# Cross-attention layer: attention outputs packed and divided through transfers, a chunk's tail moved one phase on

## The chip, the cores and the metric

One core of a Trainium2 chip runs the whole kernel. The metric is device time in microseconds for one execution; lower is better. The core's engines are TensorE (PE: matrix products, with PEld for its weight loads), VectorE (DVE), ScalarE (ACT), GpSimd (POOL) and SyncE (SP), which here only issues transfers. Each runs its own list of instructions in order, and semaphores order them against one another. A DMA is also issued from an engine's list, and what stands behind its wait in that list waits too.

## The reference

A cross-attention layer with a feed-forward part, in float32. x has 4 batches of 1024 rows of 256, the context 4 batches of 77 rows of 256; there are 16 heads of 16.

```
q = layernorm(x) @ Wq.T ;  k, v = split(layernorm(ctx) @ Wkv.T)
p = softmax(q k^T / 4)                    # per head, over the 77 context rows
x = x + (p v, heads side by side) @ Wo.T + bo
x = x + silu(x @ W1.T + b1) @ W2.T + b2   # 256 -> 1024 -> 256
```

## The kernel before, in words

The 4096 rows of x are cut into 8 chunks of 512 (two for each batch). Accuracy is kept by splitting every operand of a product into a high part that PE multiplies at its fast float32 rate and a low remainder, and doing three products: high by high, high by low, low by high. ScalarE usually makes the high part of a PSUM tile and VectorE the low one.

A chunk is worked on in pieces spread over phases, and in phase c (the "core" chunk) several chunks are under way. `phases` calls `part1` and `part2` of each engine for phases 0 to 9, phases 2 to 5 in a hardware loop; the texts number the phases by their core chunk. In the code `core` is c, `down` c-2, `up` c-1, `nxt` and `front` c+1, and `tail` is c again in part 2.

- Part 1 of PE holds the second feed-forward layer of chunk c-2, eight "down tiles" of 12 matmuls (`down_tile`, L886), into two banks C and D, one for each half of the rows; between them the 8 pair scores of chunk c (`pair_scores`, L910), transposed so that the 77 context rows lie on partitions, and three of four "values" tiles (`values`, L841). Each values tile holds four heads, 32 partitions a head: 16 rows of p v and 16 equal rows of the sums of p, since half of the columns of `v_ones` are ones. ScalarE takes the exponentials in between (L463).
- Part 2 holds the fourth values tile, the transposes of the normalised next chunk (`turn_x`) and its query projection (`project_q`, L742), the first feed-forward layer of chunk c-1 in eight "up tiles" of 6 matmuls (`up_tile`, L827; ScalarE's Silu at L483 empties the bank), and four "scores" of the next chunk (L756), whose row maxima VectorE finds (`find_max`, L549). `turn_max` and `turned_max` (L555) turn the maxima, and SP copies them to `q_stack` (L267), from which the pair scores subtract them.
- In the same part 2 the attention output of chunk c is finished. VectorE has copied the four values tiles to `o_raw` (`save_o`, L611). PE turns them in two blocks of 8 transposes (`turn_o`), VectorE takes 4 reciprocals of the sums (L673) and 4 multiplications (L675), PE turns the result back in 8 transposes, ScalarE and VectorE split it (L499, L692), `project_o` (L856, 24 matmuls) multiplies by Wo, VectorE adds x (`add_o`, L623), PE turns the new x (x2) in 8 transposes (`turn_x2`), and ScalarE and VectorE split that for the first layer (L449, L629). All transposes share one line, L716. The first chunk's projection and x2 are done in part 1 of phase 1 instead.

VectorE also splits the Silu outputs in four steps, `split_h` 0 to 3, each a copy (L602) and a subtraction (L604) over two tiles; the texts call them splits 0 to 3. Splits 0 to 2 lie in part 2 and split 3 in part 1 of the next phase. A down tile f needs split f // 2. VectorE adds the second layer to x2 (L655), and POOL adds the vectors bo (L321) and b2 (L375), computes the 1/sqrt of the layer norm (L313, L315) and prepares the keys of a new batch (L332, L337) in phases 1, 3 and 5.

SP copies the query's parts into `q_stack` in twelve transfers per chunk (L259), loads the chunk after next into `xs` once x2 of the current chunk is there (L265), and stores the output (L242). The order of all this is written out by hand in each engine's `part1` and `part2`. Phases 8 and 9 have no core chunk: they hold the rest of the feed-forward layers of chunks 6 and 7.

Of the kernel before, what the change touches and what calls it, by code (L numbers as in the profile page):

```python
# [24 lines left out]
P = 128  # L25
# [32 lines left out]

def upto(c, n, k=0):

    i, u = c
    return i * (2 * n) + (n * u + k)


def build(nc, x, ctx_in, wqT, wkvT, woT, w1T, w2T, params, bo_d, b2_d, out):
# [4 lines left out]
    with es:  # L70
# [3 lines left out]
        def sem(name):  # L74
            return es.enter_context(nc.semaphore(name))


# [21 lines left out]
        v_ones = sb("v_ones", [NK, H, 2, HD])  # L99
# [14 lines left out]
        neg_max_t = sb("neg_max_t", [H, C], F32R)  # L114
# [3 lines left out]
        o_nat = xn  # L118
        x2 = [sb(f"x2_{u}", [P, QT, D]) for u in range(2)]
# [6 lines left out]
        k_rows_v = k_rows[:, :, :].rearrange("p (t g) n -> p t g n", t=KT)  # L126

# [30 lines left out]
            y_ps y_ready""".split()  # L158
        S = {n: sem(n) for n in names}
        x_loaded = [sem(f"x_loaded_{u}") for u in range(2)]  # L160
        out_stored = [sem(f"out_stored_{u}") for u in range(2)]
# [5 lines left out]

        def f32(ap):
            return ap.bitcast(F32)
# [19 lines left out]
        def maxima_at(front, place):  # L189


            if front is None:
                return ()
            if second(front):
                return {"start": (0,), "half divided": (1,), "divided": (2,), "turned": (3,)}.get(place, ())
            return {"turned": (0,), "projected": (1,), "residual": (2,), "end": (3,)}.get(place, ())

        def phases(eng, part1, part2):


            def phase(c, p=None):

                core = c if p is None or p < NC else None
                down = step(c, -2) if p is None or p >= 2 else None
                nxt = step(c, 1) if p is None or p + 1 < NC else None
                up = step(c, -1) if p is None or 1 <= p <= NC else None
                part1(core, down, nxt)
                part2(core, nxt, up, c[1] == 1)
# [10 lines left out]
        def _(sp):  # L219
# [8 lines left out]
            def part1(core, down, nxt):  # L228
                if second(core):
                    sp.wait_ge(S["x2_ready"], upto(FIRST, 2, 2))  # L230
                    sp.dma_start(xs[0][:], x_d[2]).then_inc(x_loaded[0], 16)
# [12 lines left out]
            def part2(tail, front, up, new_batch):  # L244
                if front is None:
# [15 lines left out]
                i, u = step(front, 1)  # L261
                if tail is not None and not first(tail) and not (isinstance(i, int) and i * 2 + u >= NC):

                    sp.wait_ge(S["x2_ready"], upto(tail, 2, 2))
                    sp.dma_start(xs[u][:], x_d[i * 2 + u]).then_inc(x_loaded[u], 16)  # L265
                sp.wait_ge(S["mt_ready"], upto(front, 1, 1))
                sp.dma_start(f32(q_stack[3:P:8, :, :]), f32(neg_max_t[:]).unsqueeze(1).broadcast_to([H, NP, C])  # L267
# [9 lines left out]
        def _(pool):  # L277
# [80 lines left out]
            def part1(core, down, nxt):  # L358
# [11 lines left out]
            def part2(tail, front, up, new_batch):  # L370
                if tail is not None:

                    _, u = tail
                    pool.wait_ge(S["x2t_ps"], upto(tail, KT, KT))
# [6 lines left out]
        def _(act):  # L381
# [9 lines left out]
            def place_values(b):  # L391

                act.activation(v_ones[:, :, 0, :],
# [13 lines left out]


# [37 lines left out]
            def turned_x2(c):  # L446
                for k in range(KT):
                    act.wait_ge(S["x2t_ps"], upto(c, KT, k + 1))
                    act.activation(x2t[0][:, k, :], BANK[AB[k]], ACT.Copy).then_inc(S["x2_hi_ready"], 1)  # L449

            def part1(core, down, nxt):
                if core is None:
                    return
# [4 lines left out]
                for g in range(NP):  # L458
# [6 lines left out]
                    if second(core) and g == 1:  # L465
                        turned_x2(FIRST)
# [3 lines left out]
            def part2(tail, front, up, new_batch):  # L470
# [14 lines left out]

                if front is not None and not second(front):
# [4 lines left out]
                silu(2)  # L491
# [4 lines left out]
                if tail is not None:  # L496
# [3 lines left out]
                silu(3, 4, 5, 6, 7)  # L500
                if tail is not None and not first(tail):
                    turned_x2(tail)
# [4 lines left out]
        def _(dve):  # L507
# [45 lines left out]
            def turned_max(c):  # L553
                dve.wait_ge(S["mt_ps"], upto(c, 1, 1))
                dve.tensor_copy(neg_max_t[:], TURNED[0][0:H, :]).then_inc(S["mt_ready"], 1)  # L555
# [56 lines left out]

            def add_o(c):
# [11 lines left out]

            def x2_lo(c):
# [5 lines left out]
            def part1(core, down, nxt):  # L632
                if second(core):
                    add_o(FIRST)
                    x2_lo(FIRST)
                if nxt is not None and not second(nxt):
                    stats_of(nxt)
                if down is not None:
                    split_h(down, 3)
                if nxt is not None and not second(nxt):  # L640
                    mean_var(nxt)
# [4 lines left out]
                if nxt is not None and not second(nxt):  # L646
                    normalise(nxt)
                save_o(core, 1)
                if down is not None:
                    _, u = down  # L650
                    dve.wait_ge(S["x2b_ready"], upto(down, 1, 1))
                    for s in range(2):
                        dve.wait_ge(S["y_ps"], upto(down, 2, s + 1))
                        y = x2[u][:, 2 * s:2 * s + 2, :]
                        dve.tensor_tensor(y, BANK[CD[s]].rearrange("p (q d) -> p q d", q=2), y, ALU.add  # L655
                                          ).then_inc(S["y_ready"], 1)

            def part2(tail, front, up, new_batch):
                def maxima(place):
                    for q in maxima_at(front, place):  # L660
                        find_max(front, q)

# [383 lines left out]
```

## Time and profile before

| what | us |
|---|---|
| median of 3 runs | 385.67 (385.22 to 386.44) |
| the profiled execution | 387.2 |
| its span, first to last instruction | 385.5 |
| PE busy | 368.9 (96%) |
| VectorE busy | 258.4 (67%) |
| ScalarE busy | 171.5 (44%) |
| GpSimd busy | 80.8 (21%) |

"Busy" is the time in which an engine had an instruction under way; matmuls are pipelined, so their single durations overlap, and the step from one to the next is read from the chain. The granted clock of TensorE over the run is 0.995 of full speed. Times in the rows count from the start of the span. "Releaser" is the instruction whose end let the waiting one go.

### The profile page before, as it was taken

To read this page: it belongs to the slowest core of one execution; us is meant where nothing else is said; L and a number is where in the kernel's file an instruction comes from. 1 tells how busy PE (TensorE), PEld (TensorE's weight loads), DVE (VectorE), ACT (ScalarE), POOL (GpSimd) and SP (SyncE) were. 2 spreads that over 40 slices of the span, in tenths; PEclk is the share of its full clock that TensorE was granted. 3 is DMA by queue.
4 is the path that set the end of the run, shared out by engine and by line. 5 is a ranking of instruction groups with operands and counts; after the bars stand their busy time and mean duration, and the time that the engine had idled before them with its cause. 6 is when DMAs were issued, how large, how long until landed. Compare 5 with 4: busy or idle time off the path is not lost.

```text
span 385.5 us, 6288 instructions
## 1 busy us (share of the span) xinstructions
PE 368.9 (96%) x2440; PEld 289.9 (75%) x2440; DVE 258.4 (67%) x443; ACT 171.5 (44%) x224; POOL 80.8 (21%) x71
## 2 busy tenths in 40 slices
PE   7878969999999999999999999999999999999996
PEld 7655447378857996688858986788768885789896
DVE  4882484578948887578948786688856991674251
ACT  3475515562564345542554345644545255431220
POOL 7389102600230023300330024200320020002000
PEclk9999998999999999999999999999999999999999
DMA  7763333026201640135201730144201520100101
GB/s 259 275 177 77 82 92 74 1 49 171 27 2 57 160 89 0 56 75 144 27 0 54 189 55 0 54 103 115 28 30 37 155 27 2 54 2 2 54 0 56
DMA packets 19365, 28.06 MB, mean 73 GB/s; under 512 B 2395, under 2 KB 11407, under 8 KB 19087
## 3 DMA queue, kind: packets, MB, share of 16 engines
q1 hardware_dynamic: 18048, 25.75, 25.4%
q10 hardware_dynamic: 1039, 1.37, 1.0%
q0 software_dynamic: 256, 0.63, 0.6%
q8 instruction: 15, 0.25, 0.3%
q14 instruction: 7, 0.06, 0.0%
HBM read 7.93 MB, written 4.19 MB: 31 GB/s over the span
## 4 chain that ended last, share of the span: by engine, by line
PE 80%; DVE 6%; DMA 5%; ACT 4%; SPq 2%; issue 1%; ACTq 0%
PE ps L886 23%; PE ps L827 22%; PE ps L841 8%; PE ps L716 7%; PE ps L856 7%; PE ps L742 5%; PE ps L910 5%; PE ps L756 3%; DMA x<-in_x 3%; DMA q_stack<-neg_max_t 2%; SPq L259 2%; ACT probs L463 2%; DVE xt_lo L692 1%; DVE neg_max L549 1%; DVE x2t_lo L629 1%
## 5 line engine op out<-in xcount | busy, mean ns | idle before, releaser
L463 ACT ACTIVATE probs<-ps 77x1024 f32<-77x1024 f32 x64 | 61.6, 1017 | 59.5 <-PE ps L910 59.4
L483 ACT ACTIVATE h_full<-ps,par 128x512 f32<-128x512 f32 x64 | 43.9, 688 | 83.8 <-PE ps L827 83.7
L886 PE MATMUL ps<-w_hi,h_hi 128*128 128x256 f32 x256 | 75.3, 294 | 0.1
L886 PE MATMUL ps<-w_lo,h_hi 128*128 128x256 f32 x256 | 72.0, 281 | 0.0
L886 PE MATMUL ps<-w_hi,h_lo 128*128 128x256 f32 x256 | 71.9, 281 | 0.0
L375 POOL TENSOR_TENSOR x<-x,b_row 128x1024 f32<-128x1024 f32 x8 | 20.4, 2552 | 215.8 <-PE ps L716 215.8
L886 PEld LDWEIGHTS ps<-w_hi,h_hi 128*128 128x128 f32 x256 | 48.1, 188 | 17.9 <-issue 17.5
L549 DVE TENSOR_REDUCE neg_max<-ps 128x8 fp32r<-128x616 f32 x64 | 48.0, 793 | 8.3 <-PE ps L756 8.1
L604 DVE TENSOR_TENSOR h_lo<-h_full,h_hi 128x1024 fp32r<-128x1024 f32 x32 | 51.7, 1615 | 1.1
L886 PEld LDWEIGHTS ps<-w_lo,h_hi 128*128 128x128 f32 x256 | 48.2, 188 | 0.0
L886 PEld LDWEIGHTS ps<-w_hi,h_lo 128*128 128x128 f32 x256 | 48.2, 188 | 0.0
L827 PE MATMUL ps<-x2t_hi,w_hi 128*128 128x512 f32 x128 | 41.9, 408 | 0.6 <-DVE x2t_lo L629 0.6
L827 PE MATMUL ps<-x2t_lo,w_hi 128*128 128x512 f32 x128 | 40.0, 394 | 0.0
L827 PE MATMUL ps<-x2t_hi,w_lo 128*128 128x512 f32 x128 | 40.0, 393 | 0.0
L611 DVE COPY o_raw<-ps 128x512 f32<-128x512 f32 x32 | 21.9, 686 | 25.1 <-PE ps L841 25.0
L655 DVE TENSOR_TENSOR x<-ps,x 128x512 f32<-128x512 f32 x16 | 11.0, 691 | 35.6 <-PE ps L886 35.5
L841 PE MATMUL ps<-probs,v_ones 77*32 77x512 f32 x256 | 34.1, 604 | 0.1
L827 PEld LDWEIGHTS ps<-x2t_lo,w_hi 128*128 128x128 f32 x128 | 24.1, 188 | 5.6
L827 PEld LDWEIGHTS ps<-x2t_hi,w_lo 128*128 128x128 f32 x128 | 24.0, 188 | 5.6
L602 DVE CAST h_hi<-h_full 128x1024 fp32r<-128x1024 f32 x32 | 22.7, 708 | 7.8 <-ACT h_full L483 7.2
L756 PE MATMUL ps<-k_diag,qt_hi 128*128 128x308 f32 x128 | 25.7, 315 | 1.0 <-DVE neg_max L549 0.9
L756 PEld LDWEIGHTS ps<-k_diag,qt_hi 128*128 128x128 f32 x128 | 20.7, 188 | 6.1 <-DVE neg_max L549 3.0
(91 smaller groups left out, 543.1 us busy)
## 6 DMA issues: line engine op xcount, KB each, us to landing
q_stack<-qt_hi SPq DMA_DIRECT2D x64, 128.0 KB, 2.6
x<-in_x SPq DMA_DIRECT2D x8, 512.0 KB, 3.8
q_stack<-qt_lo SPq DMA_DIRECT2D x32, 128.0 KB, 2.6
out<-x SPq DMA_DIRECT2D x7, 512.0 KB, 2.8
q_stack<-neg_max_t SPq DMA_DIRECT2D x8, 256.0 KB, 4.3
h_full<-in_w1T SPq DMA_DIRECT2D x1, 1024.0 KB, 9.3
h_full<-in_w2T SPq DMA_DIRECT2D x1, 1024.0 KB, 11.2
probs<-in_wkvT ACTq DMA_DIRECT2D x1, 512.0 KB, 5.9
```

Of the source, the lines that this page charges most:

```text
L463: act.activation(probs[0:NK, g % PTR, :, :], PAIR[g % 2][0:NK], ACT.Exp, scale=SCALE).then_inc(S["exp_ready"], 1)
L483: act.activation(h_full[:, f, :], BANK[CD[f % 2]], ACT.Silu, bias=par[:, B1 + f:B1 + f + 1]).then_inc(S["h_full_ready"], 1)
L549: dve.tensor_reduce(neg_max[:, q, :].rearrange("p (a h) -> p a h", a=2)[:, :, QPT * t:QPT * t + QPT], PAIR[t][:, :, 0:HPT // 2 * NK].rearr ...
L602: dve.tensor_copy(h[0][:, t, :], h_full[:, t, :]).then_inc(S["h_hi_ready"], 1)
L604: dve.tensor_tensor(h[1][:, t, :], h_full[:, t, :], f32(h[0][:, t, :]), ALU.subtract).then_inc(S["h_lo_ready"], 1)
L611: dve.tensor_copy(o_raw[:, j, :], BANK[AB[j % 2]]).then_inc(S["o_raw_ready"], 1)
L716: return pe.transpose(dst, src, f32(ident[0:n, 0:n]))
L756: last = pe.matmul(PAIR[t][:, a, 0:HPT // 2 * NK], qt[0][:, t, q * P:(q + 1) * P], k_diag[:, t, HPT // 2 * a:HPT // 2 * (a + 1), :], start ...
L827: last = pe.matmul(BANK[CD[f % 2]], w1[w][:, k, f * P:(f + 1) * P], x2t[a][:, k, :], start=(n == 0 and k == 0), stop=(n == 2 and k == KT - 1))
L841: last = pe.matmul(BANK[AB[j % 2]][32 * n:32 * n + 32, :], v_ones[:, 4 * j + n, :, :].rearrange("k e d -> k (e d)"), probs[0:NK, (2 * j + ...
L856: last = pe.matmul(BANK[AB[s]][:, q * D:(q + 1) * D], xt[a][:, k, (2 * s + q) * P:(2 * s + q + 1) * P], wo[w][:, k, :], start=(m == 0), st ...
L886: last = pe.matmul(BANK[CD[s]][:, q * D:(q + 1) * D], h[a][:, f, (2 * s + q) * P:(2 * s + q + 1) * P], w2[w][:, f, :], start=(f == 0 and q ...
```

## The change

For chunks 1 to 7 (chunk 0 keeps the old way) the turning of the attention output is replaced by transfers on SP's queue. `v_ones` now has the value columns and the ones alternating, so of each head's 32 rows the even ones are p v and the odd ones the sum. For each of two halves t of the 256 outputs (two saved tiles each):

- `gather_o`: per saved tile one transfer takes the sum row of its 4 heads to `sums`, as 32 partitions of 64 numbers, and one the 64 even rows to `o_all[t]`;
- `invert_sums`: VectorE takes one reciprocal over 64 x 64 numbers;
- `rows_of_inv`: two transfers put each inverse on rows, 16 rows of 512; `spread_inv`: one transfer repeats each row 8 times to 128 partitions, `inv_all[t]`;
- `scale_o`: VectorE multiplies the two 128 x 512 tiles, and the product is split (`o_hi` on ScalarE, `o_lo` on VectorE) already in the layout that `project_o` needs.

`o_all` and `inv_all` lie in tiles 6 and 7 of `h_full` and of the low part of h. ScalarE's Silu of tile 6 therefore stands behind `o_hi(0)`.

A chunk's projection, residual and x2 move to part 1 of the next phase, among the down tiles; the load of x moves there too, and POOL's addition of b2 to part 2 of the next phase. Splits 2 and 3 lie in part 1, split 1 at the end of part 2. `down_tile` waits for its half's own bank (the Silu of tile 6 or 7) in place of both.

```
# SP, part 1: x is loaded, then
+    if core is not None and not first(core):
+        gather_o(core, 0)
+        gather_o(core, 1)
     # ... the output store of chunk c-2
# SP, part 2
+    if tail is not None and not first(tail):
+        gather_o(tail, 2)
+        rows_of_inv(tail, 0)
+        gather_o(tail, 3)
+        spread_inv(tail, 0)
+        rows_of_inv(tail, 1)
     # ... then the query copies; behind the first four of them:
+        spread_inv(tail, 1)

+def gather_o(c, j):
+    t, part = j // 2, j % 2
+    sp.wait_ge(S["o_raw_ready"], upto(c, QT, j + 1))
+    sp.dma_start(sums[32 * part:32 * part + 32, t, :], o_raw[1:P:32, j, :])
+    sp.dma_start(o_all[t][HALF * part:HALF * part + HALF, :], o_raw[0:P:2, j, :])
+def rows_of_inv(c, t):
+    sp.wait_ge(S["inv_ready"], beyond_first(c, KT, t + 1))
+    for half in range(2):
+        sp.dma_start(inv_rows[H * t + half:H * t + H:2, :], inv[:, t, :])
+def spread_inv(c, t):
+    sp.wait_ge(inv_rows_loaded[t], beyond_first(c, 32, 32))
+    sp.dma_start(inv_all[t], inv_rows[H * t:H * t + H, :].unsqueeze(1).broadcast_to([H, HPT, C]))

# VectorE, part 1 (with a core chunk)
+    split_h(down, 2); add_o(prev); split_h(down, 3); x2_lo(prev)
     stats_of(nxt); save_o(core, 0)
+    mean_var(nxt)                       # from ahead of save_o(core, 0)
     normalise(nxt); save_o(core, 1)
     # the second layer's sums (add_y) of chunk c-2
+    invert_sums(core, 0)
# VectorE, part 2 (not the first chunk)
     # save_o 2 and 3 with turned_lo 0 and 1
     split_h(up, 0)
+    invert_sums(tail, 1)
     # queries_lo
+    find_max(front, 0); find_max(front, 1); scale_o(tail, 0)
+    find_max(front, 2); o_lo(tail, 0)
+    find_max(front, 3); turned_max(front)
+    scale_o(tail, 1); o_lo(tail, 1); split_h(up, 1)
# the last chunk, with no front: scale_o 0, o_lo 0, splits 1 and 2, scale_o 1, o_lo 1

# PE, part 1
     down_tile(0); down_tile(1)
+    project_o(prev)
     pair_scores(0); pair_scores(1)
     down_tile(2)
+    turn_x2(prev)
     down_tile(3); down_tile(4) # ... as before
# PE, part 2: turn_x 0, values 3, turn_x 1
+    up_tiles(0, 1); project_q(front); up_tiles(2, 3)
+    scores(front, 0); up_tiles(4); scores(front, 1); up_tiles(5)
+    scores(front, 2); up_tiles(6); scores(front, 3); up_tiles(7)
     turn_max(front)
# phase 1: pair scores 4 and 5 ahead of up tile 0, 6 and 7 ahead of up tile 1
# end of phase 0: +keep_busy(BANK["D"], 8) ahead of turn_max   (8 dummy transposes)
# phase 8: first halves of the down tiles, project_o, second halves with turn_x2 ahead of f = 3
```

## Rows read from the trace of the kernel before

**Rows 1.** Windows by phase: stretch, length, busy PE, PEld, DVE, ACT, POOL (counts), clock, DMA

```profile
57.10:97.98 40.88, 38.66 (x236) 28.78 (x237) 26.46 (x50) 19.49 (x27) 8.95 (x7) 0.96 0.29 71
...
183.47:226.07 42.60, 42.60 (x291) 33.81 (x290) 31.94 (x54) 20.43 (x27) 6.20 (x4) 1.00 0.26 68
...
330.20:359.61 29.41, 29.33 (x201) 26.84 (x202) 16.28 (x25) 8.74 (x13) 2.40 (x1) 1.00 0.06 19
```

**Rows 2.** Chain of waits, phase 4: start, length, what, instructions

```profile
183.47 4.27 PE ps L886 x36
...
204.57 0.87 PE ps L716 x8
205.44 1.39 PE ps L827 x6
...
214.72 2.88 PE ps L856 x24
...
218.97 0.57 PE ps L756 x4
...
225.19 0.88 PE ps L716 x8
```

**Rows 3.** Timeline of VectorE, phase 4: start, length, instruction, [idle before <-releaser]

```profile
183.95 3.30 DVE L604 TENSOR_TENSOR h_lo<-h_full,h_hi 128x1024 fp32r<-128x1024 f32 x1
...
201.81 0.68 DVE L611 COPY o_raw<-ps 128x512 f32<-128x512 f32 x1
...
205.04 0.26 DVE L673 RECIPROCAL rsum<-ps 128x16 f32<-128x16 f32 x1 [0.50 <-PE ps L716]
...
209.28 1.23 DVE L604 TENSOR_TENSOR h_lo<-h_full,h_hi 128x1024 fp32r<-128x1024 f32 x1
...
217.76 1.28 DVE L623 TENSOR_TENSOR x<-ps,x 128x512 f32<-128x512 f32 x2
...
221.26 1.50 DVE L549 TENSOR_REDUCE neg_max<-ps 128x8 fp32r<-128x616 f32 x2 [0.46 <-PE ps L756]
...
225.23 0.68 DVE L555 CAST neg_max_t<-ps 16x512 fp32r<-16x512 f32 x1 [0.50 <-PE ps L765]
```

**Rows 4.** DMA issues: line, count, KB each, median us to landing

```profile
q_stack<-qt_hi SPq DMA_DIRECT2D x64, 128.0 KB, 2.6
x<-in_x SPq DMA_DIRECT2D x8, 512.0 KB, 3.8
...
q_stack<-neg_max_t SPq DMA_DIRECT2D x8, 256.0 KB, 4.3
```

**Rows 5.** Timeline of SP's queue, phase 4 (issues)

```profile
211.24 5.25 SPq L259 DMA_DIRECT2D q_stack<-qt_hi  x8
```

**Rows 6.** Chain of waits, phase 1

```profile
57.11 4.60 PE ps L856 x24
...
70.43 0.90 issue
```

**Rows 7.** Windows, start of phase 1 (columns as above)

```profile
58.00:60.00 2.00, 2.00 (x11) 2.00 (x11) 0.00 (x0) 0.00 (x0) 0.00 (x0) 0.50 0.63 76
```

**Rows 8.** Timeline of GpSimd

```profile
183.56 2.61 POOL L375 TENSOR_TENSOR x<-x,b_row 128x1024 f32<-128x1024 f32 x1 [25.88 <-PE ps L716]
...
237.75 2.37 POOL L321 TENSOR_TENSOR x<-x,bo_row 128x1024 f32<-128x1024 f32 x1 [1.65 <-DVE xn L531]
240.09 2.42 POOL L332 TENSOR_TENSOR k_diag<-k_hi,head_mask 128x616 fp32r<-128x616 f32 x2
242.44 0.70 POOL L337 CAST k_stack<-k_rows 128x616 fp32r x1
...
347.96 2.40 POOL L375 TENSOR_TENSOR x<-x,b_row 128x1024 f32<-128x1024 f32 x1 [33.68 <-PE ps L716]
```

**Rows 9.** Timeline of VectorE beside GpSimd's last addition

```profile
348.25 1.29 DVE L629 TENSOR_TENSOR x2t_lo<-ps,x2t_hi 128x512 fp32r<-128x512 f32 x2 [1.32 <-ACT x2t_hi L449]
349.45 1.45 DVE L602 CAST h_hi<-h_full 128x1024 fp32r<-128x1024 f32 x1
```

More of the change, by code:

```diff
@@ L444, in _, with part1 @@
             place_values(0)
[L446 to L451, printed above, removed]
+            def part1(core, down, nxt, prev):
                 if core is None:
+                    turned_x2(prev)
                     return
@@ L495, in part2 @@
                     place_values(front[0])
-                if tail is not None:
+                if first(tail):
                     for k in range(KT):
@@ L649, in part1 @@
                 if down is not None:
[L650 to L656, printed above, removed]
+                    add_y(down, 0)
+                    add_y(down, 1)
+                if not first(core):
+                    invert_sums(core, 0)
             def part2(tail, front, up, new_batch):
-                def maxima(place):
-                    for q in maxima_at(front, place):
-                        find_max(front, q)
                 for k in range(KT):
@@ L678, in part2 @@
                         if q == 1:
-                            maxima("half divided")
-                maxima("divided")
+                            find_max(front, 1)
+                    find_max(front, 2)
+                    find_max(front, 3)
+                    turned_max(front)
+                    o_lo(tail, 0)
+                    o_lo(tail, 1)
+                    return
                 if up is not None:
                     split_h(up, 0)
-                if front is not None and not second(front):
+                if tail is not None:
+                    invert_sums(tail, 1)
@@ L687, in part2 @@
                     find_max(front, 3)
                     turned_max(front)
-                if tail is not None:
-                    for k in range(KT):
-                        dve.wait_ge(S["o_hi_ready"], upto(tail, KT, k + 1))
-                        dve.tensor_tensor(xt[1][:, k, :], BANK[AB[k]], f32(xt[0][:, k, :]), ALU.subtract
-                                          ).then_inc(S["o_lo_ready"], 1)
-                if first(tail):
-                    return
-                maxima("turned")
@@ L697, in part2 @@
[L697 to L706 removed]
+                if tail is not None and front is None:
+                    split_h(up, 1)
                     split_h(up, 2)
                 if tail is not None:
[L709 removed]
+                    scale_o(tail, 1)
+                    o_lo(tail, 1)
@@ L711, in _ @@
+                if up is not None and (tail is None or front is not None):
+                    split_h(up, 1)
             phases(dve, part1, part2)
@@ L868, in turn_x2, with part1 @@
                     last.then_inc(S["x2t_ps"], 1)
-            def part1(core, down, nxt):
+            def part1(core, down, nxt, prev):
+                late = prev is not None
                 def down_tile(f, halves=(0, 1)):
```

287 lines of the change are left out of this document (175 added, 112 removed).

## The prediction

> **What bounds the kernel now.** I read the busy time of the engines first (TensorE, called PE here, 96%, VectorE 67%, ScalarE 44%), then busy time phase by phase, then the chain of waits, and only then the other engines inside one phase. Phase 4 stands for the five in the middle, 2 to 6: it takes 42.60 us and PE is busy in all of it [rows 1], and the chain there is PE pieces end to end [rows 2]. So in the middle a microsecond of PE work removed is a microsecond won, unless a new wait takes it. Phase 4 runs from 183.47 to 226.07, and the reader is to see in the chain that no other engine stands in it, and in VectorE's timeline that its gaps are short where PE depends on it.
>
> **Term 1, transposes removed.** For chunks 1 to 7 PE no longer turns the four saved tiles (two blocks of 8 transposes) nor turns the divided result back (one block of 8). Each block is 0.87 us of the chain [rows 2]: 3 x 0.87 = 2.61 us a chunk, 7 x 2.61 = 18.3 us. Projection (2.88) and the x2 transposes (0.88) only move to the next phase's first part, behind the first two second-layer tiles. VectorE exchanges four reciprocals and four multiplications per chunk for two and two of other shapes, without gain or loss to PE except where PE waits for them (term 2). The multiplication has the shape of half of the 128x1024 subtraction at 1.23 us: 0.65 us [rows 3]. The reciprocal, 64 columns instead of 16, has no row: at least the 0.26 us of 16 columns, at most four times that, 1.04; I take 0.65, the middle.
>
> **The transfers that replace them.** The walk is in phase 4's times. Without the turned blocks and with the projection moved, PE does: first-layer tiles 0 and 1 (1.39 each) to 204.57 and 205.96, the query projection, as many columns as two of them, to 208.74, then scores (0.57) and first-layer tiles up to turn_max, which ends at 219.70 (its old end, 225.19, less 2.61 and 2.88) [rows 2]. On SP's queue eight query copies take 5.25 us to issue [rows 5], 0.65 each, and land after 2.6 us; the replicated maxima, 16 rows spread over 128 partitions as the inverses will be, land after 4.3 us [rows 4]. VectorE has the third saved tile ready about 203.1 (its old copy ends at 202.49 [rows 3], and the reciprocal now stands ahead of it). SP then issues two gathers to 204.4, two row copies of the first inverses to 205.7, two gathers to 207.0. The rows land at 205.7 + 2.6 = 208.3; the spread follows and lands at 212.6. VectorE wants it after its second maxima, about 215.4: 2.8 us of slack. The second half: its sums land about 209, the reciprocal is done at 209.7, rows issued by 211, the first four query copies by 213.6, the spread lands by 218.5; the multiplication comes after turned_max, about 221: 2.5 us of slack. The query copies end by 219, and the maxima need SP at 221: hidden. The moved load of x is issued when both halves of x2 are added, about 8.4 us into the next phase, and lands 3.8 us later [rows 4] at 12.3; the statistics then end just as the first values tile (13.8) is ready to be saved. The second saved tile is ready at 18.4, its sums by 21.7, the reciprocal is reached at 22.6: 0.9 us spare. Cover thinner than that is paid 1:1 by the query projection.
>
> **Term 2, new waits of PE at each phase boundary.** (a) VectorE's maxima run in step with PE, waiting 0.46 us in each quarter [rows 3]. A multiplication (0.65) after the second and a subtraction (0.65) after the third overrun by 0.2 each: turn_max is 0.4 late. (b) The projection needs both low halves: after turned_max (0.5 of wait and 0.7 [rows 3]) come the multiplication 0.65, a ScalarE copy, taken at the 0.68 of VectorE's copy of the same shape, and the subtraction 0.65, about 3.2 us after turn_max, against 2.85 us of second-layer tiles (8/12 of 4.27) that cover it: 0.3 to 0.4 late, taken as 0.3. (c) add_o (1.28 [rows 3]) stands behind splits 1 and 2 (1.9 each) on VectorE, so x2 is ready about 8.4 into the phase, when PE has passed pair scores and tile 2 at 8.1: 0.3 late. Sum 1.0 us. Bounds: 0, if VectorE's queue is as quick as its old gaps allow, and 2.0, with a 1.04 us reciprocal and each hop 0.2 us longer. Each down tile needs the low half that VectorE now makes one place later (splits 1 to 3): by this walk ready 0.5 us or more ahead. That each second-layer half waits for its own bank keeps the last Silu off this path; it would otherwise cost up to one Silu. Steady phases 2 to 6: 5 x (-2.61 + 1.0) = -8.0. The boundary into phase 7 repeats (b) and (c): +0.6.
>
> **Term 3, phase 1.** Before, it takes 40.88 us with PE busy 38.66 [rows 1]. Interleaving pair scores 4 and 5 ahead of first-layer tile 0 saves about 0.9 us, the wait in the chain at 70.43, where PE stood behind the exponentials [rows 6]. The two waits around the turned blocks, about 0.9, go. But no second-layer work lies under the new reciprocal: it waits for the sums gathered from the second saved tile (by the walk 71.9, then 0.5 of issue and 2.6: 75.0), ends 75.65, and holds back two saves and two subtractions (2.5), so the query projection starts at 78.2 where PE was free at 74.85. Then 2.78 of projection, six first-layer tiles at 1.39, four scores at 0.57, half a block of transposes for turn_max and the 0.4 of (a): the phase ends at 92.4 where the old one without its moved parts (3.74) would at 94.24: -1.8. The eight extra dummy transposes before phase 1 lie in an idle stretch; the clock then is at half, 0.50 (1.2 of 2.4 GHz), and the projection takes 4.60 instead of 2.88 us [rows 2, 6, 7]. If they keep it up, 1.7 us are won; if the new 3.3 us wait drops it once more, as much is lost. I take 0 between.
>
> **Term 4, the end.** From the last values tile to the last chunk's first layer: 29.41 us before, no wait to speak of [rows 1]. After, PE does 8 first-layer tiles (11.1), the second layer of chunk 6 (11.4), the projection (2.88) and 8 transposes (0.88). But here nothing else covers the inverse chain. Counted from the last values tile: the third saved tile is ready at 0.7, four issues, 2.6 and 4.3 follow, so the first spread lands at 10.2; multiplication, copy and subtraction end at 12.2, splits 1 and 2 at 16.1, the second multiplication, copy and subtraction at 18.1, split 3 at 20.1, so tiles 6 and 7 of the first half start at 20.1, where PE's work alone would have them at 15.5. Adding 1.4 for them, 2.88, 5.7 for the second half and 0.88 gives 31.0: +1.6. Bounds -2.6 (all waits hidden) and +4 (each hop 1 us longer).
>
> **Sum.** -1.8 - 8.0 + 0.6 + 1.6 = -7.6 (term 1 is inside them). The profiled execution took 387.2 us, its span 385.5: 1.7 outside. Span after 377.9, execution 379.6; the median of the runs, 385.67, is 1.5 below the profiled one, so 378.1 us.
>
> **A rule weighed.** VectorE's 128x1024 subtraction takes 3.30 us instead of 1.23 beside GpSimd's b2 addition (183.56 to 186.17) [rows 3, 8]; a cast from SBUF beside 347.96 to 350.36 takes 1.45, while a subtraction with one operand in PSUM beside the same addition takes 0.65 each [rows 8, 9]. The Trainium skill, SBUF — State Buffer, section Who interferes with whom, has that as an exclusive lock: a VectorE instruction with two SBUF inputs, or in a two-port mode, waits until GpSimd's ends, one with a single SBUF input outside those modes does not. The rows agree; by the rule the new reciprocals pass GpSimd freely, and the first rival falls.
>
> **Rivals.** *GpSimd's burst holds up the reciprocal (slower).* GpSimd's b2 addition now follows its bo addition and, in phases 1, 3 and 5, the key spread: 2.37 + 2.42 + 0.70 + 2.61 us in a row [rows 8], ending in phase 5 about 246.5 in old times, with the new reciprocal queued at 242.7 ahead of the saves. If that SBUF instruction waits like the cast, two phases lose 2.9 us each after 0.9 of slack and phase 1 (burst to 79.9, reciprocal at 80.5) 4.9: +10.7, 388.8 us. For it: the 1.45 us cast. Against: it could slip in between two GpSimd instructions, and then only the rest of one is lost. It decides the sign from 7.6 us on.
> *The inverse chain is late.* Gathers and row copies of 256-byte pieces might take 4.3 us like the maxima instead of 2.6. The first spread then lands 3.4 us later, 0.6 past its slack: multiplication, and behind it the third maxima and PE's scores, wait 0.6 x 6; the end loses 3.4, phase 1 1.7: +8.7, 386.8 us. Against: the 128 KB copies land in 2.6 us [rows 4].
> *Everything hides.* The boundary waits vanish (5.6 us) and the clock before phase 1 is kept (1.7): 370.8 us. For it: VectorE's subtraction at the boundary, 3.30 us [rows 3], no longer meets GpSimd, which my step in (c) credits at 1.9 for the whole split, but not beyond.
> *The moves win nothing* because PE waits as long as it turned: 2.6 us at every boundary is outside my bounds for (a) to (c) together: 385.7 us.
>
> **Chances.** Forecast (374.5 to 381.5) 0.57; everything hides 0.18; GpSimd's burst 0.08; inverse chain late 0.13, half of it on either side; nothing won 0.04. The range 369 to 385.5 leaves out GpSimd's burst, half of the late chain and tails of the second case. A difference under 0.3% (1.2 us) can't be told from none. Faster 0.82, same 0.05, slower 0.13.
>
> **What would show it.** Right: 168 PE instructions fewer on the transposing line, middle phases of about 41 us, PE waits under 0.5 us each on neg_max, xt_lo and x2, the slow 3.30 us subtractions gone. Wrong: VectorE's multiplication waiting for a transfer before the third maxima; the new reciprocal over 1 us or starting when GpSimd's burst ends; statistics waiting over 1 us for x; a fallen clock in phase 1 or the end; phases at 42.6.

## The result, and the profile after

The kernel after takes 374.24 us (median of 4 executions, 372.64 to 374.44), the kernel before beside it 385.58: a ratio of 0.969 [0.9664, 0.9716], 11.3 us won where 7.6 were forecast. The time lies inside the range, 0.3 us below the forecast's own range and 3.9 below the forecast itself. The two profiled spans differ by more, 385.5 to 370.9, 14.6 us, because the profiled execution of before was 1.6 us above its median and that of after 1.6 below; the ledger below is of the spans. Each of the two has the size of one fall of TensorE's granted clock: before's profiled execution has one at its first projection [rows 6, 7], and after's lacks the one at the end that most of the later profiled executions show.

Busy time by phase, after, in the form of [rows 1]; the first row shown is phase 2 without its last 0.4 us, the next three are phases 4, 5 and 6, the last is the stretch from the last values tile to the last chunk's first layer:

```profile
core 0: us, PE busy (x) PEld busy (x) DVE busy (x) ACT busy (x) POOL busy (x), PEclk, DMA share, GB/s
...
88.56:129.60 41.04, 39.81 (x260) 31.08 (x260) 29.02 (x49) 20.21 (x26) 5.94 (x4) 1.00 0.43 100
...
170.85:211.41 40.56, 40.32 (x266) 31.61 (x266) 29.10 (x49) 20.63 (x27) 5.93 (x4) 1.00 0.43 102
211.41:251.60 40.19, 40.15 (x265) 31.33 (x264) 29.01 (x49) 20.82 (x28) 8.96 (x7) 1.00 0.42 99
251.60:291.90 40.30, 40.26 (x267) 31.53 (x267) 29.02 (x49) 20.55 (x27) 5.93 (x4) 1.00 0.43 101
...
314.57:344.85 30.28, 27.30 (x177) 24.44 (x178) 15.29 (x21) 8.92 (x13) 2.39 (x1) 1.00 0.23 47
```

From the end of turn_max to the next, a middle phase went from 42.60 us [rows 1] to between 40.2 and 41.5, and PE is still busy in nearly all of it. Of the stretches shown only two have idle time worth a name: phase 2 (1.2 us) and the end (3.0 us). The chain of waits across the boundary into phase 4 answers to [rows 2]:

```profile
169.03 1.38 PE ps L914 x6
170.41 0.03 issue
170.45 0.41 PE ps L852 x4
170.85 0.21 issue
171.06 3.11 PE ps L975 x24
174.17 2.84 PE ps L943 x24
177.02 0.69 PE ps L1004 x4
177.71 1.61 PE ps L975 x12
179.32 0.87 PE ps L803 x8
```

The last first-layer tile (L914), turn_max (L852), two down tiles (L975), the projection (L943), two pair scores (L1004), a down tile and the x2 transposes (L803) follow one another with 0.2 us of idle time in all. VectorE in phase 4, answering to [rows 3]:

```profile
199.03 1.23 DVE L659 TENSOR_TENSOR h_lo<-h_full,h_hi 128x1024 fp32r<-128x1024 f32 x1
200.18 0.54 DVE L670 RECIPROCAL inv<-sums 64x64 f32<-64x64 f32 x1
...
205.41 1.50 DVE L604 TENSOR_REDUCE neg_max<-ps 128x8 fp32r<-128x616 f32 x2 [0.45 <-PE ps L843]
206.84 0.68 DVE L675 TENSOR_TENSOR o_raw<-h_full 128x512 f32<-128x512 f32 x1
207.44 1.50 DVE L604 TENSOR_REDUCE neg_max<-ps 128x8 fp32r<-128x616 f32 x2
208.85 0.68 DVE L694 TENSOR_TENSOR xt_lo<-o_raw,xt_hi 128x512 fp32r<-128x512 f32 x1
209.45 1.50 DVE L604 TENSOR_REDUCE neg_max<-ps 128x8 fp32r<-128x616 f32 x2
211.44 0.68 DVE L610 CAST max_inv<-ps 16x512 fp32r<-16x512 f32 x1 [0.50 <-PE ps L852]
```

The multiplication (L675) and the low half (L694) fill the gaps between the maxima exactly: none waits for a transfer, and of the maxima shown only the second (205.41) still wait for PE. The subtraction that took 3.30 us beside GpSimd's b2 addition [rows 3, 8] is 1.23 here (1.225 in the mean of 32).

What PE does wait for, in the waits of PE over the whole span (columns: total us, times, longest):

```profile
PE ps L975 <- DVE h_lo L659: 2.2, 1, 2.2
...
PE ps L1004 <- DMA q_stack<-max_inv: 1.8, 2, 1.2
PE ps L829 <- DVE xt_lo L591: 1.6, 2, 1.4
PE ps L943 <- DVE xt_lo L694: 1.2, 1, 1.2
```

The first row is the end, the second is the pair scores behind the copy of the maxima, the third mostly the query projection in phase 1 (1.41 us at 74.42), the last the first chunk's projection at 56.06. SP's queue in phase 4 shows where the second comes from; it answers to [rows 5] (L302 the query copies, L252 the spreads, L307 the maxima):

```profile
198.55 0.64 SPq L252 DMA_DIRECT2D h_full<-max_inv  x1
...
202.28 2.71 SPq L302 DMA_DIRECT2D q_stack<-qt_hi  x4
205.03 0.60 SPq L252 DMA_DIRECT2D h_lo<-max_inv  x1
205.68 4.41 SPq L302 DMA_DIRECT2D q_stack<-qt_hi  x4
210.12 2.56 SPq L302 DMA_DIRECT2D q_stack<-qt_lo  x4
212.81 0.61 SPq L307 DMA_DIRECT2D q_stack<-max_inv  x1
```

The four query copies right behind the second spread take 4.41 us to issue where the four ahead of it take 2.71. The turned maxima are ready at 212.11 (211.44 + 0.67), and SP comes to them 0.7 us later. They land 4.3 us after the issue, as before [rows 4]: about 217.1, and PE's pair scores start at 217.21. There is no slack left. In phase 2 SP starts its query copies 0.7 us later, counted back from the end of turn_max, and one of the last four takes 1.42 us; there PE pays:

```profile
91.28 0.61 SPq L307 DMA_DIRECT2D q_stack<-max_inv  x1
```

```profile
95.66 0.69 PE L1004 MATMUL ps<-q_stack,k_stack 64*77 64x512 f32 x4 [1.23 <-DMA q_stack<-max_inv]
```

The maxima are issued at 91.28, turn_max having ended at 88.56, and PE is idle 1.23 us for them. In phase 3, where one more of the copies takes 1.39 us, it is 0.55 us.

**Ledger of the spans.** Start of the run to the first projection: 57.11 to 56.06, -1.05 (it lay at 55.25 to 57.54 in the kernels that followed, so nothing of the change). Phase 1 without the moved parts: 37.14 to 32.50, -4.6, of which 1.5 is the projection at full clock (4.60 [rows 6] to 3.09). Five middle phases: -10.3. Phase 7's first part: +0.32. The end: 29.41 to 30.28, +0.87. Last chunk's two layers: +0.16. Sum -14.6.

### The profile page after: what moved, and what is told of

Same layout as the page of the kernel before. It is cut to its first block, busy times and chain, and to the rows that moved or that the text cites. A ratio compares the mean times of both kernels' runs of the same rounds, so it can differ in the third digit from the quotient of the medians.

```text
span 370.9 us, 6098 instructions
## 1 busy us (share of the span) xinstructions
PE 351.5 (95%) x2280; PEld 273.5 (74%) x2280; DVE 240.4 (65%) x415; ACT 172.6 (47%) x224; POOL 79.4 (21%) x71
## 4 chain that ended last, share of the span: by engine, by line
PE 66%; DVE 10%; SPq 9%; DMA 7%; ACT 5%; issue 2%; ACTq 0%; DVEq 0%
PE ps L975 23%; PE ps L914 16%; PE ps L928 8%; SPq L302 8%; PE ps L1004 5%; PE ps L803 4%; PE ps L943 4%; DMA q_stack<-max_inv 3%; DMA x<-in_x 3%; PE ps L829 3%; DVE neg_max L604 2%; PE ps L843 2%; DVE h_lo L659 2%; ACT probs L508 2%; ACT h_full L528 1%
## 5 line engine op out<-in xcount | busy, mean ns | idle before, releaser
L975 PE MATMUL ps<-w_hi,h_hi 128*128 128x256 f32 x256 | 75.8, 296 | 2.5 <-DVE h_lo L659 2.2
L975 PE MATMUL ps<-w_hi,h_lo 128*128 128x256 f32 x256 | 72.1, 282 | 0.0
L975 PE MATMUL ps<-w_lo,h_hi 128*128 128x256 f32 x256 | 72.0, 281 | 0.0
L528 ACT ACTIVATE h_full<-ps,par 128x512 f32<-128x512 f32 x64 | 43.5, 688 | 48.8 <-PE ps L914 48.7
L975 PEld LDWEIGHTS ps<-w_hi,h_hi 128*128 128x128 f32 x256 | 48.2, 188 | 20.9 <-issue 16.3
L975 PEld LDWEIGHTS ps<-w_lo,h_hi 128*128 128x128 f32 x256 | 48.2, 188 | 0.1
L975 PEld LDWEIGHTS ps<-w_hi,h_lo 128*128 128x128 f32 x256 | 48.2, 188 | 0.0
L914 PE MATMUL ps<-x2t_hi,w_hi 128*128 128x512 f32 x128 | 40.9, 401 | 0.7 <-ACT h_full L528 0.7
L353 POOL TENSOR_TENSOR var_eps<-mv,eps 128x4 f32<-128x4 f32 x8 | 1.8, 221 | 185.7 <-DVE mv L580 185.7
L914 PE MATMUL ps<-x2t_lo,w_hi 128*128 128x512 f32 x128 | 40.1, 394 | 0.0
L914 PE MATMUL ps<-x2t_hi,w_lo 128*128 128x512 f32 x128 | 40.0, 394 | 0.0
L659 DVE TENSOR_TENSOR h_lo<-h_full,h_hi 128x1024 fp32r<-128x1024 f32 x32 | 39.2, 1225 | 1.1
L415 POOL TENSOR_TENSOR x<-x,b_row 128x1024 f32<-128x1024 f32 x8 | 19.2, 2395 | 64.9 <-PE ps L803 64.9
L914 PEld LDWEIGHTS ps<-x2t_lo,w_hi 128*128 128x128 f32 x128 | 24.1, 188 | 5.6
L914 PEld LDWEIGHTS ps<-x2t_hi,w_lo 128*128 128x128 f32 x128 | 24.1, 188 | 5.6
```

What stands on the lines that cost most here:

```text
L415: pool.tensor_tensor(x2[u][:], x2[u][:], b2_row[:].unsqueeze(1).broadcast_to([P, QT, D]), ALU.add).then_inc(S["x2b_ready"], 1)
L528: act.activation(h_full[:, f, :], BANK[CD[f % 2]], ACT.Silu, bias=par[:, B1 + f:B1 + f + 1]).then_inc(S["h_full_ready"], 1)
L659: dve.tensor_tensor(h[1][:, t, :], h_full[:, t, :], f32(h[0][:, t, :]), ALU.subtract).then_inc(S["h_lo_ready"], 1)
L914: last = pe.matmul(BANK[CD[f % 2]], w1[w][:, k, f * P:(f + 1) * P], x2t[a][:, k, :], start=(n == 0 and k == 0), stop=(n == 2 and k == KT - 1))
L975: last = pe.matmul(BANK[CD[s]][:, q * D:(q + 1) * D], h[a][:, f, (2 * s + q) * P:(2 * s + q + 1) * P], w2[w][:, f, :], start=(f == 0 and q ...
```

## The experiments

Before was timed beside each group of runs at 384.77 to 385.31 us. Ratios are to before, with a 95% interval. The groups ran on three chips. The first holds after once more, the removed work put back, the copy on ScalarE's queue and the longer queue of SP; across groups the ratios compare best.

**After, once more.**

> The changed kernel once more, as the measure for the others of this call. Both theories: about 374.2 us, one execution in several 1.6 us faster when TensorE's clock does not fall at the projection of phase 1 (the profiled execution of after had it at full speed there, 3.09 us; before it took 4.60).

374.77 us, 0.9722 [0.9695, 0.9749], with the same waits (2.0 us for the maxima, twice). In this execution the granted clock fell at the end, behind PE's wait for the last chunk's low half (columns as above):

```profile
334.00:336.00 2.00, 1.51 (x10) 1.51 (x11) 0.44 (x1) 0.00 (x0) 0.00 (x0) 0.85 0.00 0
336.00:338.00 2.00, 2.00 (x12) 2.00 (x11) 0.69 (x1) 0.00 (x0) 0.00 (x0) 0.50 0.00 0
```

PE is busy in all of the second stretch and does 12 matmuls in 2 us, at 0.50 (1.2 of 2.4 GHz); the profiled execution of after did 20 in the same stretch at 1.00. The second layer's tiles and the projection right behind the wait take 1.5 us longer by it, about what separates after's profiled execution from its median, so the runs below are compared with this one's median. Nine of the profiled executions, one of each run, have this wait of 2.17 us at the end: the clock fell behind it in seven and held in two, of which after's is one.

**The removed PE work put back.** 24 transposes a chunk that nobody reads, behind the query projection:

```
                 up_tiles(0, 1); project_q(front)
+                pe.wait_ge(S["o_raw_ready"], upto(tail, QT, QT))
+                keep_busy(BANK["A"], 24)
```

> 24 dummy transposes (into a free bank, nothing reads them) put back behind the query projection for chunks 1 to 7: PE's removed work without the waits and steps around it. If the gain is PE work removed (theory A), the time rises by nearly 7 x 2.61 = 18.3 us, less what the added time gives back at the boundaries where PE waits for the maxima's transfer (1.23 + 0.55 us) and in the last chunk's wait (about 2.6): 13.5 to 18.3 us, to 388 to 392.5 us. If the gain comes from the new order and the division by transfer, and PE had room (theory B), it rises by less than 8 us.

389.92 us, 1.0127 [1.01, 1.0154]: 15.2 us above after, of 18.3 us of added work. The waits for the maxima are gone from PE's list, and a phase is as long as before:

```profile
134.45:177.27 42.82, 42.75 (x288) 33.76 (x287) 29.02 (x50) 20.84 (x28) 8.94 (x7) 1.00 0.40 95
```

So the gain is PE's removed work. Of the 3 us that do not come back, 1.8 to 2.0 are the waits that the added work covers, and about 1 us is missing in the last chunk's stretch. Without the removal, the rest of the change is 5.2 us slower than before.

**The copy of the maxima on ScalarE's queue**, between the last Silu and the second high half, in place of the end of SP's queue:

```
-  sp.wait_ge(S["mt_ready"], ...); sp.dma_start(q_stack[3:P:8], neg_max_t ...)   # all but the first chunk
   silu(6, 7)
+  copy_maxima(act, front)
   o_hi(1)
```

> The transfer of the maxima is issued from ScalarE's queue, behind Silu 7 and ahead of the second o_hi, instead of behind twelve query copies on SyncE's. If SyncE's queue is what the pair scores wait for at the boundaries into phases 2 and 3 (theory A: 1.23 and 0.55 us, near 0 at the others), the two waits go: 1.5 to 2.0 us faster, about 372.4 us. If those waits are for the transfer itself or for the copies ahead of it in the rings (theory B), nothing changes (within 0.5 us), or 0.6 us at each boundary is lost for ScalarE's issue ahead of o_hi (+3.6).

373.0 us, 0.9682 [0.9652, 0.9712], 1.8 below after, and the wait of the pair scores for the maxima is no longer among PE's waits. In phase 4 the issue stands at 211.29, right behind the turned maxima (210.58 + 0.68), where SP's stood 0.7 us behind them. The intervals overlap, so the size rests on the vanished 1.8 to 2.0 us of wait as much as on the times.

**SP's queue made longer.** Four small transfers of 8 KB into a scratch tile that nobody reads, ahead of the maxima, 0.6 us of issue each:

```
+                for n in range(4):
+                    sp.dma_start(scratch[:, n, :], f32(ident[0:32, 0:64])).then_inc(scratch_done, 16)
                 sp.wait_ge(S["mt_ready"], upto(front, 1, 1))
```

> Four transfers of 8 KB into a scratch tile, which nothing reads, are issued on SyncE ahead of the maxima: about 4 x 0.6 = 2.4 us more of its queue per chunk, hardly any bytes. If SyncE's queue is at its bound (theory A: maxima issued 1.1 us behind their copy, landing within 0.1 us of PE in phases 4 to 6), PE waits about 2.4 us more at each of 6 boundaries: +12 to +15 us, 386 to 389 us. If SyncE has slack (as the prediction had it, 2 us; theory B): under +3 us.

402.78 us, 1.0459 [1.0433, 1.0485]: 28.0 us slower than after, twice what was expected. PE's waits for the maxima (L1010 is the pair scores in this kernel) and the granted clock behind one of them:

```profile
PE ps L1010 <- DMA q_stack<-max_inv: 20.7, 7, 4.5
```

```profile
192.00:194.00 2.00, 2.00 (x9) 1.27 (x10) 0.22 (x1) 1.42 (x2) 0.00 (x0) 0.50 0.74 238
194.00:196.00 2.00, 2.00 (x14) 2.00 (x14) 0.00 (x0) 0.51 (x1) 0.00 (x0) 0.68 0.00 0
```

Six of the seven waits stand in phases 2 to 7, 2.45 to 4.49 us each; the seventh, 2.0 us, is the first chunk's. In all they are 18.9 us more than after's 1.8, and in each of the six phases the 2.5 us or more of added issue became 2.4 to 3.3 us of added wait, so the queue had no slack, as the walk of SP above says. The other 9 us are the clock: behind each of the six waits PE runs at 0.50 for about 3 us (6 behind the longest), and in phase 4 the pair scores and the down tile there take 1.14 and 2.68 us in the chain where they take 0.69 and 1.61 in after. Phases 3 to 6 are each longer by the added wait and 1.5 to 1.6 us more, phase 2 with the longest wait by 2.8 us more. That the wait costs half as much again in clock was in neither expectation.

**More dummy transposes ahead of the first projection, and fewer.** Two groups of 8 stand there. One, behind the first turn_max, is in both kernels; the other, ahead of it, came with the change. The projection ran at full clock in after and at half in before [rows 7]. One run lengthens the group that both kernels have, the other leaves out the added one:

```
# one run, start of phase 1
                 if second(core):
-                    keep_busy(BANK["D"], 8)
+                    keep_busy(BANK["D"], 18)
# the other run, end of phase 0
-                    keep_busy(BANK["D"], 8)
                     turn_max(front)
```

> 18 instead of 8 dummy transposes stand ahead of the first chunk's projection, so that TensorE is busy through 1.1 of the 1.2 us in which it waited for the low half there. Theory A (the clock falls because PE stood idle ahead of the projection, in most executions but not all; at half clock the projection takes 4.6 instead of 3.1 us): the clock stays at full speed there in every execution, median 1.3 to 1.7 us below the changed kernel's (374.8 in the last call), 373.1 to 373.5, and the spread between executions shrinks. Theory B (the clock falls for the waits before, around the first chunk's scores): no change, 374.8.

> One part undone: the eight dummy transposes ahead of turn_max at the end of phase 0 are left out. Theory A (they are what keeps the clock at the first chunk's projection, where before it fell to half; in all eight profiled executions with them it stayed): the projection takes 4.6 us again, +1.5 us, 375.7 to 376.5. Theory B (the clock falls or not by chance or by work further back): as the changed kernel, 374.2 to 374.8.

With 18: 374.48 us, 0.9716 [0.9682, 0.9749]. Without the added 8: 374.46, 0.9721 [0.968, 0.9762]. Neither differs from after. The window at the first projection of the kernel without the added 8, the stretch of [rows 7]:

```profile
58.00:60.00 2.00, 2.00 (x19) 2.00 (x18) 0.69 (x1) 0.00 (x0) 0.00 (x0) 1.00 0.70 84
```

The clock stays at 1.00 without the added dummies, behind the same two waits of PE as in before's trace (1.01 us ahead of turn_max, 1.18 ahead of the projection); the theory that they hold it up falls. [Rows 7] shows one execution of before. No run leaves out the group that both kernels have.

**The last chunk's end**, split 1 ahead of the multiplication that waits for the spread:

```
+                if tail is not None and front is None:
+                    split_h(up, 1)
                 if tail is not None:
                     scale_o(tail, 0)
```

> For the last chunk alone, VectorE's split 1 goes ahead of its first multiplication, into the 2.24 us in which VectorE waits there for the spread inverses; nothing else is changed. Theory A (at the end VectorE's chain behind the spread is the bound, PE waits 3.0 us in all for the low halves): split 1's 1.87 us leave the chain, -1.4 to -1.9 us, about 373.1. Theory B (the transfers are the bound there, and what follows only fills the wait): within 0.4 us.

372.41 us, 0.9667 [0.963, 0.9704], 2.4 below after (2.1 by the ratios). In after VectorE stands 2.24 us before that multiplication with a split ready behind it:

```profile
323.56 0.69 DVE L675 TENSOR_TENSOR o_raw<-h_full 128x512 f32<-128x512 f32 x1 [2.24 <-DMA h_full<-max_inv]
```

PE's longest wait there goes from 2.2 to 1.6 us, and the stretch is 1.0 us shorter than in after's trace. The rest fits the clock: behind the wait of 2.17 us it fell in seven of nine profiled executions, which makes the stretch 1.5 us longer (31.7 against 30.2 us); in the one of this kernel and of the three others with this edit, with waits of 1.0 to 1.6 us, it fell in none. How often it falls over all executions isn't known, since only one of each run was profiled.

**Both banks again**, the first second-layer half waiting for both Silus as in before:

```
-  pe.wait_ge(S["h_full_ready"], upto(down, FT, FT - 1 + s))
+  pe.wait_ge(S["h_full_ready"], upto(down, FT, FT if len(halves) == 2 else FT - 1 + s))
```

> One part undone: the first half of down tile 0 waits for both banks again (Silu of tiles 6 and 7), not for its own. By the prediction's words that would cost up to one Silu, 0.69 us, at each of six boundaries: up to +4.1 us. By the trace of after the first down tile starts only 0.1 us ahead of the end of the last Silu in phase 4 (171.06 against 171.14), because the turned maxima stand between: +0.1 to +0.3 us a boundary, +0.6 to +1.8 us, 375.4 to 376.6.

374.56 us, 0.9733 [0.97, 0.9766]: no change. The chain at the same boundary, to be read beside that of after across the boundary into phase 4:

```profile
169.38 0.02 issue
169.41 0.70 ACT h_full L528
170.11 0.12 issue
170.23 3.11 PE ps L975 x24
```

With both banks the Silu (L528) is in the chain in turn_max's place, but PE is idle behind turn_max for only 0.41 us, where after has 0.21 of issue: turn_max, which stands between the last up tile and the first down tile, covers part of the Silu. The rest is a wait of PE at all six boundaries:

```profile
PE ps L975 <- ACT h_full L528: 2.3, 6, 0.4
```

No wait for the maxima is left in this trace, where after has 1.8 us. So the time stays the same because one wait took the place of the other in phases 2 and 3: phase 2 is 40.7 us long where after's is 41.5, and phases 5 and 6 are 40.7 where after's are 40.2. What the own bank is worth once the maxima have a queue of their own wasn't tried.

**Phase 1's order as before**, both up tiles ahead of the first values tile:

```
-                    values(core, 0); pair_scores(4); pair_scores(5); up_tile(FIRST, 0)
-                    values(core, 1); pair_scores(6); pair_scores(7); up_tile(FIRST, 1)
+                    up_tile(FIRST, 0); up_tile(FIRST, 1)
+                    values(core, 0); pair_scores(4); pair_scores(5)
+                    values(core, 1); pair_scores(6); pair_scores(7)
```

> One part undone: in phase 1 the two first-layer tiles stand ahead of the first values tile again, as before the change, not between the pair scores. By the prediction that order had PE wait 0.9 us behind the exponentials: +0.9 us, about 375.4 us. If the exponentials are hidden anyway by the wait for the reciprocal behind them (rival): within 0.4 us.

377.97 us, 0.9825 [0.9791, 0.9859], 3.2 us slower than after (4.0 by the ratios), where 0.9 was the price that the prediction gave it. The saved tiles come later, so do the sums, and VectorE's reciprocal with two saves and two subtractions behind it holds the query projection:

```profile
74.00:77.00 3.00, 0.09 (x1) 0.00 (x0) 2.85 (x5) 2.84 (x4) 3.00 (x4) 0.97 0.13 46
77.00:80.00 3.00, 2.92 (x7) 2.34 (x8) 2.68 (x2) 0.31 (x1) 2.49 (x2) 0.50 0.28 100
```

```profile
77.08 1.22 PE L829 MATMUL ps<-xt_hi,wq_hi 128*128 128x512 f32 x2 [2.98 <-DVE xt_lo L591]
```

PE idles 2.98 us in place of 1.41, and the clock then falls to 0.50: the projection takes 4.49 us in the chain where after's takes 2.9. This is the loss that the prediction feared for the new order, and it belongs to the old one.

**Two edits together, and with phase 1's first reciprocal late.** The maxima on ScalarE's queue with the earlier split 1 of the last chunk; the same with 18 dummies; and the first pair with the reciprocal of chunk 1's first half behind the saves and subtractions of phase 1:

```
-                if not first(core):
+                if not first(core) and not second(core):
                     invert_sums(core, 0)
 ...
+                if second(tail):
+                    invert_sums(tail, 0)        # ahead of split_h(up, 0)
```

> Maxima from ScalarE and split 1 ahead at the end, without the ten further dummies: the measure for the invert_late kernel, and the version that should stand. Theory A (the further dummies did nothing, as their own run says): as the three edits together, 370.8 us within 0.5. Theory B: 0.5 to 1.5 us above it.

> The three edits together: maxima from ScalarE's queue, 18 dummies ahead of the first projection, split 1 ahead at the end. If the three waits are independent (theory A): -1.8 - 1.5 - 1.7 = -5.0 against the changed kernel, about 369.8 us. If one of the waits only hid another (theory B): under -3 us.

> On top of the maxima from ScalarE and split 1 ahead at the end: in phase 1 alone VectorE takes the first reciprocal behind the two saves and two subtractions, where it waited 1.81 us for the gathered sums and PE then 1.41 us for the low half. Theory A (that wait is paid 1:1 by the query projection, and the spread has 3 us of slack): 1.4 us less than the kernel with the two other edits alone, more where the clock fell in that wait (it did in one profiled execution). Theory B (SyncE's queue, which then waits for the reciprocal, delays the query copies by as much): no gain.

The pair: 370.97 us, 0.9643 [0.9604, 0.9682]; with the dummies 370.82, 0.9626 [0.9602, 0.965]; with the late reciprocal 370.57, 0.9623 [0.9589, 0.9658]. The three can't be told from one another; all lie below after's [0.9695, 0.9749]. With the late reciprocal PE's wait at the query projection stays 1.41 us, and VectorE's rows there show why:

```profile
74.13 0.69 DVE L598 TENSOR_TENSOR xt_lo<-ps,xt_hi 128x512 fp32r<-128x512 f32 x1 [0.29 <-ACT xt_hi L444]
74.74 0.53 DVE L677 RECIPROCAL inv<-sums 64x64 f32<-64x64 f32 x1
```

The low half waits for ScalarE's high half with no reciprocal ahead of it: in this order what PE waits for is turn, ScalarE, VectorE, one after the other. The version to keep is the pair alone, 3.8 us below after in medians and 3.0 by the ratios. SP's queue is still close to its bound: in the traces of the second and the third kernel PE's pair scores wait 1.5 and 0.7 us for the last query copies.

## Why the prediction came out right, step by step

The mechanism was right, and terms 2 to 4 all came out cheaper than forecast: by the spans term 2 by 2.3 us, term 3 by 1.3 beside the clock, term 4 by 0.7. None cancelled another, so the spans differ by 14.6 us where 7.6 were forecast. That the medians, 11.3 us apart, lie nearer to the forecast is luck: the 3.3 us between the two differences have the size of two falls of the clock, the one in before's profiled execution and the one at the end that after's lacks. Of the prediction's own signs, the 160 fewer PE records (168 less 8 dummies), the phases of about 41 us and the 1.23 us subtractions came true; waits of PE under 0.5 us on xt_lo did not (1.41 us in phase 1), and the fallen clock at the end, named as a sign of being wrong, came in seven of nine profiled executions.

**Term 1 held.** With the transposes put back, 15.2 of 18.3 us return. Its VectorE prices were near: the multiplication 0.68 (0.65 taken), the reciprocal 0.536 in the median, 0.534 to 0.546 over 14 (0.65 taken, between 0.26 and 1.04).

**Term 2 failed in its size.** The 1.0 us a boundary measured 0.2 to 0.6 in phases 4 to 6 (40.20 to 40.55 us from turn_max's end to the next, against 42.60 - 2.61 = 39.99) and 0.55 over the five, the waits for the maxima included. (a) The maxima with a multiplication or a subtraction between them follow at 2.0 us (205.41, 207.44, 209.45), the pitch of PE's own steps; the fourth end at 210.95, and PE is free for turn_max at 210.97. (b) The 0.5 us of wait ahead of turned_max [rows 3] was counted behind turn_max; it lies beside it, for the cast starts at 211.44, 0.03 after turn_max ends. So the low half is there 2.7 us after turn_max (214.11) and not 3.2, and the projection starts at 214.16. (c) inherits that: x2 is ready at 219.03, 7.6 us into the phase and not 8.4, ahead of PE at 219.4. The bound of 0 for this term, "if VectorE's queue is as quick as its old gaps allow", was the nearer end, so the five phases gave 10.3 and not 8.0.

**The transfers failed in one sentence: "The query copies end by 219, and the maxima need SP at 221: hidden."** The eight copies were priced at 0.65 us each from [rows 5]; four of them, behind the spread, take 4.41 us. The maxima lose the 2 us of slack and PE waits 1.23 and 0.55 us in phases 2 and 3. The 2 us were slack of SP alone: by the prediction's own rows a copy issued at 221 lands at 225.3, and PE wants it behind two down tiles and the projection, at 219.70 + 2.85 + 2.88 = 225.4. That landing was not walked. The runs show it from both sides: another queue for that copy takes the waits away, four more issues make 18.9 us of them. In each of phases 1 to 6 the second copy behind the second spread takes 1.7 to 2.0 us to issue, the third 0.7 to 1.2; why wasn't tried. The slacks of the two spreads were right in kind: the first, issued at 198.55, lands about 4.3 us later, at 202.9, and is wanted at 206.84.

**Term 3 had the right sign for a wrong reason.** It forecast -1.8, and -3.1 came beside the clock. The reciprocal did not hold the query projection to 78.2, 21.1 us into the phase; it started at 74.42, 18.4 us into it:

```profile
70.84 0.55 DVE L670 RECIPROCAL inv<-sums 64x64 f32<-64x64 f32 x1 [1.81 <-DMA sums<-o_raw]
...
73.68 0.69 DVE L591 TENSOR_TENSOR xt_lo<-ps,xt_hi 128x512 fp32r<-128x512 f32 x1 [0.29 <-ACT xt_hi L440]
```

The walk put the second saved tile 14.8 us into the phase (71.9). The same edit that was credited with 0.9 us also brings that tile forward: it ends 13.0 us in (69.03), 15.9 us in with the old order (72.34), and its sums are there 1.8 us on, not 3.1. Even so the reciprocal is not what PE waits for in the new order: put behind the low half, it left the wait at 1.41 us. The old order costs 3 us, so the two effects are one and had to be walked together. The 8 added dummies are worth nothing that can be measured; 0 was the right value.

**Term 4** was +1.6 and is +0.9 in after's trace, by the mechanism named: VectorE waits for the spread, and splits and down tiles queue behind it. Where the clock falls behind that wait, as in seven of the nine profiled executions, it is about 1.5 us more, +2.4.

**Each half's own bank** was said to save up to one Silu a boundary, 0.69 us. By the traces it saves 0.3 to 0.4 us of wait, as turn_max covers the rest. In time it saves nothing measurable here, since PE then waits for the maxima in phases 2 and 3.

**The rivals.** GpSimd's burst does not hold up the reciprocal. In phase 5 both run at once, as VectorE's and GpSimd's timelines show:

```profile
233.67 0.54 DVE L670 RECIPROCAL inv<-sums 64x64 f32<-64x64 f32 x1
```

```profile
233.49 0.69 POOL L377 CAST k_stack<-k_rows 128x616 fp32r x1
234.14 2.39 POOL L415 TENSOR_TENSOR x<-x,b_row 128x1024 f32<-128x1024 f32 x1
```

The Trainium skill, SBUF — State Buffer, section Who interferes with whom, says that an instruction with one SBUF input outside the two-port modes does not wait for GpSimd's lock; the 0.54 us beside the cast agree. The late inverse chain did not come either: the sums are there 1.8 us after the saved tile, and the first spread lands 4 us ahead of its use. The pair of edits comes to 370.97 us, near the 370.8 of "everything hides", but that agreement is chance: the pair also changes the end, which the rival left as forecast.

## What to carry to other kernels

PE work removed from a phase that PE fills comes back for the most part (15.2 of 18.3 us here), but the work that it did was also the cover of what ends just behind it; walk the transfer queue again with the new, earlier need, and leave slack in it, since issue times stretch. A wait of PE of about 3 us has to be priced at half as much again: here each fall of the granted clock behind one cost about 1.5 us more. When an edit moves the start of a chain, re-time every link behind it, not only the wait that the edit aims at.

## What the hardware showed that was not expected

The issue of a query copy on SP's queue takes 0.61 us as a rule, but 1.7 to 2.0 us for the second copy right behind the 256 KB spread of 16 rows over 128 partitions. The spread is not the only occasion: in before, which has none there, 4 of 96 query copies take 1.0 to 2.0 us. The fall of the granted clock to 0.50 is partly chance. Over the profiled executions, one of each run, it came behind the 1.2 us wait at the first projection in one of thirteen (before's), behind the 1.41 us wait at phase 1's query projection in one of twelve, behind the 2.17 us wait at the end in seven of nine, and behind waits of 2.45 to 4.49 us in seven of seven (six with the longer SP queue, one with the old order). A fall cost about 1.5 us, 2.8 behind the longest wait. The 8 KB of sums are there 1.8 us after the saved tile ends, their issue included, under the 2.6 us from issue to landing of a 128 KB copy and the 4.3 us of a 256 KB spread [rows 4].
